# Reordered work in an attention kernel with a small expert network: last head group in the other direction, keys first in the side stage

## What was changed

The fourth group's query chunks go down from j = 7 to j = 0 like those of the others. So its first step's maxima (128 units in place of 16) are made during the third group, and its last step has 16 slots in place of 128. The split output projection P is gone: the last chunk's is made whole after the last step, as are three quarters of the chunk before it. The transposed context for the output projection is loaded into the two XT buffers by turns, in place of the one buffer HB.

In the side stage each step projects the next step's queries and its four key chunks before the value chunks, and the maxima go by key chunk, over a longer part of the step. The first load of Wo, the bias row that needs it (B) and the tail of the side stage move later. So do the loads of the second set of main weights. In the first main chunks, 16 to 21, queries are projected ahead of keys. The load of a rotation table (TAB) waits for the last rotation that used the buffer instead of being issued after the values of that chunk.

The diff, cut to its core (left out: the plumbing of P in the waits, on VectorE and in the semaphores):

```diff
...
     def kchunk(self, s, c):
-        return 4 * s + c if s < 4 else 40 + c if s >= 28 else 16 + 8 * ((s - 4) // 8) + 7 - c
+        return 4 * s + c if s < 4 else 16 + 8 * ((s - 4) // 8) + 7 - c
 
     def last_user(self, n):
-        return n // 4 if n < 16 else 35 if n >= 40 else 4 + n - 16
+        return n // 4 if n < 16 else 4 + n - 16
 
...
 
+    def main_first(self, n):
+        return halves("Q", n) + halves("K", n) + [Unit("V", n, 0), Unit("V", n, 1)]
+
     def s1_side(self, s):
-        return [Unit("S1", s, h, qt, c) for h in range(4) for qt in range(2) for c in range(2 * qt + 2)]
+        return [Unit("S1", s, h, qt, c) for c in range(4) for h in range(4) for qt in range(c // 2, 2)]
 
...
 
-                pr = [x for n in range(4 * s + 4, 4 * s + 8) for x in self.proj(n)]
-                pr = pr[:-8] + [x for x in pr[-8:] if x.kind == "K"] + [x for x in pr[-8:] if x.kind == "V"]
+                ks = [halves("K", n) for n in range(4 * s + 4, 4 * s + 8)]
+                vs = [[Unit("V", n, 0), Unit("V", n, 1)] for n in range(4 * s + 4, 4 * s + 8)]
+                q2 = halves("Q2", s + 1)
                 if s < 2:
-                    longs += even(pr, 0, 0.95)
-                    short += even(self.s1_side(s + 1), 0.75, 0.95)
+                    longs += even(q2 + ks[0] + ks[1] + ks[2] + ks[3] + vs[0] + vs[1] + vs[2] + vs[3], 0, 0.95)
+                    short += even(self.s1_side(s + 1), 0.5, 0.88)
                 else:
-                    longs += even(pr, 0, 0.6) + even(self.proj(16) + self.proj(17), 0.62, 1.0)
-                    short += even(self.s1_side(s + 1), 0.72, 0.95)
+                    longs += even(q2 + ks[0] + vs[0] + ks[1] + ks[2] + ks[3] + vs[1] + vs[2] + vs[3], 0, 0.6)
+                    longs += even(self.main_first(16) + self.main_first(17), 0.62, 1.0)
+                    short += even(self.s1_side(s + 1), 0.5, 0.88)
             else:
...
                     f = (n - 18) / 4
-                    longs += even(self.proj(n), f, f + 0.25)
+                    longs += even(self.main_first(n), f, f + 0.25)
                     short += even(self.s1_chunk(4, 7 - (n - 18)), f, f + 0.25)
-                longs += [(0.9, x) for x in halves("B")]
                 short += even(self.s1_chunk(4, 3), 0.85, 1.0)
...
                 longs += even(self.proj(16 + m + 9), 0, 0.9)
-            if (j > 0 if g < 3 else j < 7):
+            if j > 0:
                 short += even(self.s1_main(s + 1), 0, 0.9)
-            if m == 23:
-                short += even(self.s1_main(28), 0.1, 0.8)
-            elif g < 2:
+            if g < 3:
                 nxt = 4 + 8 * (g + 1)
...
             if m == 0:
+                longs += [(0.12, x) for x in halves("B")]
                 longs += [(0.25, x) for x in halves("O", 3, 0)] + [(0.3, x) for x in halves("O", 3, 1)]
-                short += even([x for u in range(2) for x in halves("T", u)], 0.6, 0.64)
-                short += even([x for u in range(2) for x in halves("N", u)], 0.7, 0.74)
+                short += even([x for u in range(2) for x in halves("T", u)], 0.76, 0.8)
+                short += even([x for u in range(2) for x in halves("N", u)], 0.84, 0.88)
             else:
...
                 pieces = pieces[j + 1:]
-            if m >= 25:
-                longs += even([x for qt in range(4) for x in halves("O", s - 1, qt)], *((0.2, 1.0) if m < 31 else (0.05, 0.45)))
+            if 25 <= m < 31:
+                longs += even([x for qt in range(4) for x in halves("O", s - 1, qt)], max(0.2, 14 / (16 * j + 16)), 1.0)
             if m == 31:
-
-                longs += even([x for qt in range(4) for x in halves("P", s, qt)], 0.68, 0.98)
+                longs += even(halves("O", s - 1, 0), 0.5, 1.0)
             block(s, longs, short, s + 1 if m < 31 else None, m > 0)
...
         self.begin[36] = len(self.slots)
-        for _ in range(6):
-            self.slots.append((None, []))
-        for qt in range(4):
-            for x in halves("O", 35, qt):
-                self.slots.append((None, [(x, 0, 1)]))
-        for _ in range(6):
+        alone([x for qt in range(1, 4) for x in halves("O", 34, qt)])
+        alone([x for qt in range(4) for x in halves("O", 35, qt)])
+        for _ in range(8):
             self.slots.append((None, []))
...
 
-    return n % 4 if n < 16 else 7 - (n - 16) % 8 if n < 40 else n - 40
+    return n % 4 if n < 16 else 7 - (n - 16) % 8
 
...
 
-    return (s - 4) % 8 if s >= 28 else 7 - (s - 4) % 8
+    return 7 - (s - 4) % 8
 
...
                                  start=(k == 0), stop=(k == 7))
-                elif x.kind == "O" and x.a == 35:
-
-                    if k == 7:
-                        i = e.matmul(aux[:, :], CT[1][:, 128 * x.b:128 * (x.b + 1)], WO[:, k, cols],
-                                     start=True, stop=True)
-                elif x.kind == "P":
-                    if k < 7:
-                        i = e.matmul(aux[:, :], HB[:, 512 * k + 128 * x.b:512 * k + 128 * (x.b + 1)],
-                                     WO[:, k, cols], start=(k == 0), stop=(k == 6))
                 else:
-                    cx = (CXS if x.a < 4 else HB[:, :]).rearrange("p (k c) -> p k c", k=8)
+                    cx = (CXS if x.a < 4 else XT[x.a % 2][:, :]).rearrange("p (k c) -> p k c", k=8)
                     i = e.matmul(aux[:, :], cx[:, k, 128 * x.b:128 * (x.b + 1)], WO[:, k, cols],
...
             copy_at[k + 1] = t
-            norm_at[k + 4] = [t]
+            norm_at[k + 4 if t + 1 < len(od.steps) else k + 3] = [t]
     last_d = od.units[max(x.u for x in od.units if x.kind == "D")]
...
         for h in range(4):
-            todo.setdefault(od.find[("V", 15, 1, 0, 0)].slot + 1 + 4 * h, []).append(("wo", h))
+            todo.setdefault(od.begin[4] - 8 + 6 * h, []).append(("wo", h))
         for wi in range(2, 8):
             for w in range(3):
-                todo.setdefault(last_unit_of_w(wi - 2).slot + 1 + 5 * w, []).append(("w", (wi, w)))
+                at = last_unit_of_w(wi - 2).slot + 1 if wi != 5 else od.find[("V", 20, 1, 0, 0)].slot
+                todo.setdefault(at + 5 * w, []).append(("w", (wi, w)))
         for x in od.units:
...
 
+    def last_rope(n):
+
+        return max((od.find[(kind, n, 1, 0, 0)] for kind in (("K",) if n < 16 else ("K", "Q"))), key=lambda y: y.rope)
+
     def sp_x(e, n):
...
         if n >= 2:
-            y = od.find[("K", n - 2, 1, 0, 0)] if n - 2 < 16 else od.find[("Q", n - 2, 1, 0, 0)]
+            y = last_rope(n - 2)
             e.wait_ge(s_rope, 3 * y.rope + 2)
...
         for n in range(1, 48):
-            at(0 if n < 2 else od.find[("V", n - 2, 1, 0, 0)].slot + 3, "x", n)
+            at(0 if n < 2 else last_rope(n - 2).slot + LAG + 1 if n < 24 else od.find[("V", n - 2, 1, 0, 0)].slot + 3, "x", n)
         for n in range(16, 24):
...
 
-            if t is not None and od.steps[t][4] and (od.steps[t][0] < 4 or od.steps[t][1] % 2 == 1) and t + 1 < len(od.steps):
-                at(k + 5, "ctx", t)
+            if t is not None and od.steps[t][4] and (od.steps[t][0] < 4 or od.steps[t][1] % 2 == 1):
+                at(k + 5 if t + 1 < len(od.steps) else k + 4, "ctx", t)
         for x in od.units:
...
                     at(od.find[("O", x.a, x.b, 0, 0)].slot0 - 12, "cxs", x)
-                elif x.b == 0 and x.a < 35:
-                    at(od.begin[x.a + 1] + 6, "cx", x)
                 elif x.b == 0:
-                    at(od.begin[35] + 64 + 12, "cx", x)
+                    at(od.begin[x.a + 1] + (6 if x.a < 35 else 4), "cx", x)
                 if x.a >= 4:
...
                     e.wait_ge(s_cs[s % 2][0], 16 * (s // 2 + 1))
-                    if s < 35:
-                        e.wait_ge(s_cs[s % 2][1], 16 * (s // 2 + 1))
-                    if s > 28:
-                        e.wait_ge(s_u, od.find[("O", s - 1, 3, 1, 0)].u + 1)
+                    e.wait_ge(s_cs[s % 2][1], 16 * (s // 2 + 1))
+                    if s >= 30:
+                        e.wait_ge(s_u, od.find[("O", s - 2, 3, 1, 0)].u + 1)
                     else:
-                        e.wait_ge(s_u, last_d.u + 1)
-                    n = 8 if s < 35 else 7
-                    e.dma_start(HB[:, 0:512 * n].rearrange("p (k c) -> p k c", k=n),
-                                ctx_d[qchunk(s), 0:n].rearrange("k p c -> p k c")).then_inc(s_cx, 16)
+                        e.wait_ge(s_u, last_unit_of_w(7).u + 1)
+                    e.dma_start(XT[s % 2][:, :].rearrange("p (k c) -> p k c", k=8),
+                                ctx_d[qchunk(s)].rearrange("k p c -> p k c")).then_inc(s_cx, 16)
                 elif what == "st":
```

More of the change, by code:

```diff
@@ L32 @@
 class Unit:
-    PARTS = {"K": 4, "Q": 4, "Q2": 2, "V": 4, "B": 4, "O": 4, "P": 4, "G": 4, "D": 4, "T": 1, "N": 1, "S1": 1, "M": 1}
+    PARTS = {"K": 4, "Q": 4, "Q2": 2, "V": 4, "B": 4, "O": 4, "G": 4, "D": 4, "T": 1, "N": 1, "S1": 1, "M": 1}
     LIGHT = ("S1", "T", "N", "M")
@@ L459, in build_program @@
```

(17 more changed lines are left out.)

## The computation

```python
# x: (8, 4096, 1024), 16 heads of 64, causal attention
Q, K, V = x @ Wq + bq, x @ Wk + bk, x @ Wv + bv
Q, K = _rope_pair(Q, K)                       # rotation over the whole model width
scores = einsum('bhqd,bhkd->bhqk', Q, K)      # causal mask, divided by 8, softmax
x = layernorm(x + (attn @ V) @ Wo + bo)
# second layer: a mixture of 8 experts, top 2, with a clipped SwiGLU, on 2048 rows
x = layernorm(x + ffn(x))
```

## Baseline

| | |
|---|---|
| Time, median of 3 runs | 2707.25 us |
| Lowest and highest | 2705.64 and 2791.71 us |
| The profiled execution's own time | 2709.56 us |
| Its span on the slowest core (core 3) | 2708.0 us |
| Busy share: TensorE, VectorE, ScalarE, GpSimd | 89%, 70%, 66%, 30% |
| Chain of waits, largest shares | TensorE 74%, VectorE 9%, no cause shown 7%, DMA 4% |

### One profiled run, no edit

One profiled execution on the slowest core, in us unless ns is written; L12 is line 12 of the kernel. 1 busy time (PEld: TensorE's weight loads), 2 busy tenths in 40 slices (PEclk: granted clock), 3 DMA queues, 4 the chain that ended last, 5 costly groups with the idle time before them and its releaser, 6 DMA issues.

```text
span 2708.0 us, 55376 instructions; the slowest of 8 cores (2692.7 to 2708.0 us)
## 1 busy us (share of the span) xinstructions
PE 2409.4 (89%) x14408; PEld 1278.1 (47%) x14408; DVE 1896.7 (70%) x3332; ACT 1791.2 (66%) x3529; POOL 824.4 (30%) x621
## 2 busy tenths in 40 slices
PE   4888798999999999999999999999986788988976
PEld 2555453445555555555555555555544333344422
DVE  3242375778887777888877777777657788888833
ACT  1344233777777777777777777877776566677776
POOL 2444664122233253232332532324331111111111
PEclk9889898999999999999999999999999999999998
DMA  9435865223233352332334423333321321211122
GB/s 168 94 70 107 188 155 145 46 53 76 49 69 78 92 127 44 71 75 45 72 73 101 100 49 71 77 58 69 83 65 48 110 86 40 80 64 65 50 72 86
DMA packets 100221, 221.45 MB, mean 82 GB/s; under 512 B 12204, under 2 KB 61128, under 8 KB 95832
## 3 DMA queue, kind: packets, MB, share of 16 engines
q0 software_dynamic: 22032, 80.23, 18.4%
q1 hardware_dynamic: 77896, 137.67, 15.9%
HBM read 241.58 MB, written 43.53 MB: 105 GB/s over the span
## 4 chain that ended last, share of the span: by engine, by line
PE 74%; DVE 9%; issue 7%; DMA 4%; ACT 3%; POOL 2%; SPq 1%; DVEq 0%; ACTq 0%; POOLq 0%
PE CTX L726 16%; PE AUX L532 15%; PE S L700 15%; PE AUX L651 9%; PE AUX L629 5%; DVE MX L779 5%; PE AUX L634 4%; PE AUX L667 4%; PE AUX L639 2%; ACT P L1097 2%; DMA XT<-x0T 1%; PE AUX L546 1%; DVE CXB L838 1%; DMA TAB<-tab 1%; PE S L703 1%
## 5 line engine op out<-in xcount | busy, mean ns | idle before, releaser
L779 DVE TENSOR_REDUCE MX<-AUX 128x1 bf16<-128x512 f32 (+3 forms) x2400 | 1460.7, 645 | 479.8 <-PE AUX L532 274.0
L1097 ACT ACTIVATE P<-S 128x512 bf16<-128x512 f32 (+3 forms) x2304 | 1208.9, 561 | 319.6 <-PE S L700 190.8
L726 PE MATMUL CTX<-P,VP 128*128 128x512 bf16 (+3 forms) x2304 | 838.5, 364 | 112.7 <-DVE CXB L838 55.0
L532 PE MATMUL AUX<-KP,QP 128*128 128x512 bf16 (+3 forms) x2400 | 844.8, 367 | 84.2 <-DVE MX L779 44.5
L700 PE MATMUL S<-QP,KP 128*128 128x512 bf16 (+3 forms) x2304 | 828.9, 365 | 0.0
L532 PEld LDWEIGHTS AUX<-KP,QP 128*128 128x128 bf16 x2400 | 232.9, 98 | 370.9 <-issue 184.8
L726 PEld LDWEIGHTS CTX<-P,VP 128*128 128x128 bf16 x2304 | 225.7, 98 | 349.1 <-issue 224.7
L700 PEld LDWEIGHTS S<-QP,KP 128*128 128x128 bf16 x2304 | 226.2, 98 | 144.4 <-issue 6.1
L823 POOL TENSOR_TENSOR ST<-EO,TAB 128x1024 bf16<-128x1024 bf16 x76 | 161.3, 2123 | 360.1 <-ACT EO L1047 323.0
L1047 ACT ACTIVATE EO<-AUX,CF 128x512 bf16<-128x512 f32 (+1 forms) x168 | 113.8, 677 | 162.5 <-PE AUX L651 157.5
L651 PE MATMUL AUX<-XT,WK 128*128 128x512 bf16 x640 | 182.5, 392 | 38.5 <-DMA XT<-x0T 27.1
(11 more groups left out here) (131 smaller groups left out, 2297.9 us busy)
## 6 DMA issues: line engine op xcount, KB each, us to landing
FW<-gu POOLq DMA_DIRECT2D x64, 512.0 KB, 5.6
XT<-xbf_d SPq DMA_DIRECT2D x24, 1024.0 KB, 5.3
TAB<-tab SPq DMA_DIRECT2D x48, 384.0 KB, 6.5
FW<-dn POOLq DMA_DIRECT2D x32, 512.0 KB, 5.5
KP<-ST SPq DMA_DIRECT2D x192, 64.0 KB, 3.9
XN<-x SPq DMA_DIRECT2D x20, 512.0 KB, 6.9
out<-XN SPq DMA_DIRECT2D x20, 512.0 KB, 2.9
QP<-q_d SPq DMA_DIRECT2D x32, 260.0 KB
```

Of the source, the lines that this page charges most:

```text
L532: i = e.matmul(aux[:, 0:cols], qp[:, qbuf(s), h, 128 * qt:128 * (qt + 1)], kp[:, n % NSLOT, h, 0:cols], start=True, stop=not masked)
L726: e.matmul(CTX[:, c0:nq], vp[:, n % NSLOT, kt % 4, VO[h]:VO[h] + 128], P[t % 3][:, c0:nq], start=first, stop=last).then_inc(s_pv, 1)
L779: e.tensor_reduce(mx[:, m, h, qt, c:c + 1], AUX[x.bank][:, 0:s1_cols(x)], axis=AX.X, op=ALU.max).then_inc(s_mx, 1)
L1097: e.activation(P[t % 3][:, c0:nq], S2[sbank(t)][:, c0:nq], AF.Exp, scale=0.125).then_inc(s_exp, 1)
```

## A guess before measuring

It took two stretches as not bound by TensorE: the last head group, paced by VectorE, and the side stage, stalled while queries pass through memory. Sum: 2707 - 50 - 25 = 2632 us, range 2588 to 2690.

## Measured

Faster: a run takes 3.1% less time than it did.

The kernel after takes 2624.97 us, median of 4 runs (2620.79 to 2816.49), against 2707.81 us before. The ratio is 0.9692, 95% interval 0.967 to 0.9714: faster by 3.1%, 83 us. The profiled span is 2623.0 us on the slowest core, core 2.

The account below looks back on a forecast made before the run.

Parts of the forecast that it names:

- 50 us for the last head group: Last head group: net gain about 50 to 75 us, taken as 50 since short steps wait for the context's store and load.
- 25 for the side stage: Side stage: with queries and keys first, its stall and smaller stalls at the earlier steps' ends shrink, 25 us.
- VectorE sets the pace: Last head group, from about 2075 us: VectorE is the limit, busy 58.0 and 63.1 us of 70 in two windows.
- The price in the third group: Third group: 112 maxima moved in cost TensorE some 24 to 27 us there, taking 72 us of VectorE from the last group.
- The sum over the steps: Last group: adding VectorE or TensorE per step, whichever is longer, gives about 605 us before and 505 to 530 after.
- The tail: After the last attention slot: 14 output half-units of 1.74 us, 24 us, with about 12 us of latency.
- The worry that eight rows' loads and stores in five buffers would stall the tail for 60 us: Strongest way to the other side: last short steps and tail stall for 60 us more; slower was given 0.08.
- the 2765 us: Time if last steps and tail stall, the side stage only moves its stalls, and the third group's 27 us are paid.
- The side stage's cause: In 260 to 310 us TensorE is busy 24.4 of 50 while first main queries travel through memory, 12.7 + 10.4 us.
- the smaller ones before it: Side stage: smaller stalls at the earlier steps' ends, to shrink with queries and keys first; part of the 25 us.

## Afterwards

### Why the prediction was right, and where it was not

The time forecast was 2632 us and 2625 came; the two terms, 50 us for the last head group and 25 for the side stage (the steps for the rows of the experts, ahead of the main steps), were measured one part at a time at 57 and about 28. Below, j is the number of a query chunk, which attends to j + 1 key chunks, so a step with a high j is long.

**Main cause.** The gain comes mostly from the last head group's order. Going up, each of its steps makes the maxima of a longer one, and TensorE waits for VectorE: 35.2 us in the group for maxima alone, against 0.3 us after. Going down, 112 of the 560 maxima lie in the third group, and each step makes those of a shorter one. With the group's part of the change alone the kernel took about 2651 us against 2708. The mechanism was tested by letting VectorE read 64 columns per maximum in place of up to 512: going up that took 60 us off, going down 27. So of the 59 us that the third and fourth group gave in the profile, 34 are shown to be VectorE's load. Part of it came by way of the clock, for which the prediction had no term: the same products kept TensorE busy 1007.9 us in the two groups before and 984.4 after. With 64 columns per maximum, going up, it was 980.9 us on a core that had 1009.8 before. That VectorE sets the pace was right but too strong: in the ascending step j = 6 it was busy 93.7 us of 106 and TensorE 94.7. Both were busy nearly nine tenths of the step, and each waited at times for the other.

**The price in the third group** was put at 24 to 27 us. The group went from 517 to 540 us, with TensorE's busy time up from 483.9 to 510.5. This step held in size and cause.

**The sum over the steps missed its levels.** The prediction said about 605 us for the last group before, "as measured", and 505 to 530 after. The traces show 647 from the group's first exponential at 2061 us, and 565. Even from 2075 us, where the prediction lets the group begin, it is 633 us to the end; 605 is near what is left without the tail (607). Taking the busier engine's time per step leaves out the waits of both on each other, some 40 us on either side (35 to 60 after), and these nearly cancelled. The difference is 82 us where the sum gave 75 to 100, so the forecast of the gain owes something to luck.

**The tail was undersized.** It was put at 24 us of output projection and 12 of latency, 36. It took 46, against 26 before: TensorE was busy 28.1 us of it and idle 17.9. On the chain of waits of the kernel after stand the contexts' way out and in again in the last step, and the next load in the tail.

```profile
2561.20 2.83 DMA ctx_d<-CT
2564.14 7.26 DMA XT<-ctx_d
...
2588.57 6.64 DMA XT<-ctx_d
2595.45 5.52 PE AUX L652 x16
```

So 7.3 us of the last step and 6.6 of the tail are context loads, and TensorE's clock is 0.61 and 0.85 there. The worry that eight rows' loads and stores in five buffers would stall the tail for 60 us did not come true; the 2765 us given for it is also not the sum of its terms, as 2707 + 60 + 27 is 2794. The turn-taking of two context buffers was of no use either: with one buffer the kernel took 2626.6 us.

**The side stage's cause was named only in part.** The prediction laid the stall from 260 to 310 us, TensorE busy 24.4 of 50, on the queries' way through memory, and credited queries and keys placed first. The stall did go (46.0 of 50 busy), and the smaller ones before it shrank as forecast: from 110 to 210 us TensorE was busy 79.4 us before and 91.5 after. But with keys ahead of queries again in the first main chunks the kernel took 2618.6 us, no slower than the whole change, and that window was still busy 45.5 of 50. What is left as the cause is the rest of the side part: the side keys before the values, the maxima by key chunk, the rotation tables sooner and the output weights Wo and the second weights later. The traces speak for the first three. TensorE's waits for rotated keys fell from 27.6 to 12.3 us. And in the kernel before, two loads of rotation tables, 13.6 and 9.2 us, stood on the chain of waits just ahead of the queries' 12.7 + 10.4; the prediction does not name them, and they are gone after. The four were not run apart, so the share of each stays open. The first main step took 10 us longer (111 to 121), which the prediction did not list; 4.7 of these are a wait for the later load of Wo, and how the rest divides over the bias row and the side stage's tail, which moved there, is not shown.

**What stays open.** With cheap maxima in both orders, going down is still 25 us faster over the two groups. The ascending last step is the place to look: it takes 108 us for 128 slots (a slot is 128 keys against 512 queries) and the output projections beside them, with VectorE busy 25.7 us only, TensorE 89.6 and its clock at 0.94, and cheap maxima left it at 110. TensorE waits there 8.7 us for exponentials, 5.4 for a context load and 4.1 for VectorE's copy. In the descending group the step of the same 128 slots, with 112 maxima in place of the output projections, takes 88. No run isolated what holds it. Context loads are another trace of the order: TensorE waited 12.5 us for them in the ascending group and 2.6 in the descending one.

### What to carry to other kernels

Where a stage makes the inputs of the next one, order the stages so that the extra work of the busiest second engine lies where that engine has room, and add the price on the engine that is full there: here the new order, which moves 112 reductions, took 82 us off the last group and its tail for 23 in the third, and of the 59 that are left 34 were shown to be the reductions' engine. Test which engine paces a stretch by making its instruction cheap without touching the other engines' work. Do it in both versions, because the difference of the two savings is the share of the order's gain that went through that engine. A sum over "the busier engine per step" gave a fair difference here and levels some 40 us or more too low, with two engines both near 90% busy.

### What the runs showed of the hardware

A maximum over 512 columns took 682 ns at the median and one over 64 columns 226 ns, about 1.02 ns for each further column ((682 - 226) / 448) on top of some 160 ns. The Trainium skill ("VectorE: DVE Perf Modes", section "Rules for kernel authors") warns that this reduction runs at the basic rate only and is the slowest of VectorE's operations on a hot path; here 2400 of them are 1469 of its 1913 busy us. By single instructions it was not the slowest in this case: the product of context and reciprocal, 64x512 with two operands, took 845 ns on average in the kernel after.

Letting VectorE read 64 columns per maximum shortened the ascending steps from j = 1 to j = 6 by 7 to 10 us each, although it took 16 to 48 us off VectorE's busy time in each. TensorE's own work takes over within a few us: in j = 6, freeing an engine that was 88% busy beside another at 89% brought back 9 us, from the waits between them and from the clock, which rose from 0.98 to 1.00.
